# Sorted rows that carry x, the attention result and the gate, with expert steps that write the output

**Profiler page.** The page is one execution under the profiler, slowest core; times in us unless marked ns, Lnnn a source line. Parts: engine busy times, 40 slices in busy tenths (PEclk is TensorE's granted clock), DMA queues, the critical chain, the costliest instruction groups (busy, mean ns, idle before and its releaser), DMA issues.

```text
span 771.0 us, 19759 instructions
## 1 busy us (share of the span) xinstructions
PE 516.4 (67%) x5739; PEld 424.9 (55%) x5740; DVE 638.9 (83%) x1560; ACT 450.3 (58%) x1049; POOL 419.2 (54%) x490
## 2 busy tenths in 40 slices
PE   1234579999998889899102344667776898899500
PEld 0133357777777779788102231445555887798500
DVE  7999797887877889889399978788887898898566
ACT  3455258888885445445266665689986454444243
POOL 3666048888402565556436642888880555565523
PEclk9975699999999999999655555799999999999955
DMA  9319901111101222222343110111111222222195
GB/s 241 109 56 360 284 19 43 44 45 45 55 1 34 76 80 70 67 75 67 94 125 111 54 56 1 38 46 41 45 41 39 72 75 70 75 79 66 31 272 163
DMA packets 77750, 64.84 MB, mean 84 GB/s; under 512 B 7962, under 2 KB 69728, under 8 KB 77696
## 3 DMA queue, kind: packets, MB, share of 16 engines
q1 hardware_dynamic: 68608, 47.27, 21.7%
q0 software_dynamic: 9088, 16.88, 6.8%
HBM read 32.77 MB, written 33.18 MB: 86 GB/s over the span
## 4 chain that ended last, share of the span: by engine, by line
PE 43%; DVE 37%; issue 8%; ACT 7%; DMA 3%; POOL 1%; DVEq 1%; SPq 0%; ACTq 0%; POOLq 0%
PE bank L1170 13%; PE bank L1169 12%; PE bank L1171 11%; PE bank L1256 3%; DVE x_sb L781 3%; DVE stats L795 3%; DVE ss L1023 2%; PE bank L1356 2%; DVE w L263 2%; DVE h L1110 2%; DVE h L1112 2%; DVE nw_a L833 1%; DVE work L777 1%; ACT tv L543 1%; DVE mv L825 1%
## 5 line engine op out<-in xcount | busy, mean ns | idle before, releaser
L511 POOL DMA_INDIRECT experts_y<-prob,ids x156 | 155.2, 995 | 165.4 <-DVE prob L1117 138.8
L702 ACT ACTIVATE pt<-bank,b 128x256 f32<-128x256 f32 x312 | 122.6, 474 | 140.2 <-PE bank L1171 131.1
L500 POOL DMA_INDIRECT sorted_rows<-w_in,pos_io x128 | 125.2, 978 | 34.4 <-issue 33.9
L1169 PE MATMUL bank<-w,h 128*128 x624 | 122.8, 219 | 4.5 <-DVE h L1112 4.4
L1170 PE MATMUL bank<-w,h 128*128 x624 | 119.9, 220 | 0.2
L1171 PE MATMUL bank<-w,h 128*128 x624 | 119.8, 220 | 0.0
L1112 DVE TENSOR_TENSOR h<-pt,h 128x512 f16<-128x512 f32 x156 | 111.5, 715 | 5.4
L1169 PE MATMUL bank<-xgt,w 128*128 128x256 f16 x312 | 85.5, 274 | 1.7 <-DVE xgt L1099 1.7
L1171 PE MATMUL bank<-xgt,w 128*128 128x256 f16 x312 | 85.5, 274 | 0.0
L1170 PE MATMUL bank<-xgt,w 128*128 128x256 f16 x312 | 85.4, 274 | 0.0
L1110 DVE CAST h<-pt 128x512 f16<-128x512 f32 x156 | 74.1, 475 | 11.0 <-ACT pt L702 9.6
(11 more groups left out here) (219 smaller groups left out, 1667.4 us busy)
## 6 DMA issues: line engine op xcount, KB each, us to landing
sorted_rows<-h SPq DMA_DIRECT2D x2, 5031.0 KB, 25.4
xg<-sorted_rows SPq DMA_DIRECT2D x78, 129.0 KB, 2.2
h<-experts_y SPq DMA_DIRECT2D x10, 512.0 KB, 5.5
x_sb<-in_L_attn_x SPq DMA_DIRECT2D x8, 512.0 KB, 5.4
w_in<-in_L_ffn_w SPq DMA_DIRECT2D x16, 256.0 KB, 3.2
w_in<-in_L_ffn_W SPq DMA_DIRECT2D x16, 256.0 KB, 3.1
out<-x_sb SPq DMA_DIRECT2D x8, 512.0 KB, 4.0
experts_y<-prob,ids POOLq DMA_INDIRECT x156
```

The source lines that it names most:

```text
L500: g.indirect_dma_start(rows_d[l][:, :], bass.IndirectOffsetOnAxis(pos_io[:, p, k:k + 1], 0), row_io[:, p, k, :].bitcast(F16), None).then_i ...
L511: g.indirect_dma_start(y_d[l][:, :], bass.IndirectOffsetOnAxis(ids[:, s % 4, t:t + 1], 0), y_sb[:, s % 2, t, :], None, bounds_check=NT * P ...
L702: a.activation(h32[:, g, c * TS:c * TS + TS], bank[:, 2 + 2 * (r % 2) + g, c * TS:c * TS + TS], ACT.Gelu if l == 0 else ACT.Relu, bias=b1[ ...
L1169: pe.matmul(out, left(0), right(0), start=start, stop=False)
```

**Starting point.**

- median of 3 runs: 775.43 us (773.42 to 777.61)
- profiled execution: 772.8 us, span 771.0 us
- busy: PE, DVE, ACT, POOL: 516.4, 638.9, 450.3, 419.2 us
- chain that ended last: PE 43%, DVE 37%, issue 8%, ACT 7%, DMA 3%
- HBM read, written: 32.77 MB, 33.18 MB
- mean granted TensorE clock: 0.867

**Computes.**

```python
x = L0_attn_x                                   # (16, 512, 128)
xn = layernorm(x)
s = softmax_attention(xn, Wq, Wk, Wv)           # per sequence of 512
e = max(top2(xn @ gate_w + gate_b))             # one expert of 8
g = silu(2 * (gelu(xn @ w1[e] + b1[e]) @ w2[e] + b2[e]))
x = x + s * g
xn = layernorm(x)
q, k, v = split(xn @ W_qkv.T)                   # 16 heads of 8
q, k = softplus(l2norm(q)), softplus(l2norm(k))
s = (q @ (k.T @ v) * scale) / (q @ (sum(k) + 1e-6))
p = softmax(xn @ router_W + router_b); e = argmax(p)
g = silu(p[e] * (relu(xn @ W1[e] + b1[e]) @ W2[e] + b2[e]))
x = x + s * g
```

**Patch.** One SBUF tile `rows` now holds, for each token, its float16 halves, its number, its gate, x and a slot for the attention result. The scatter sends these rows straight from there, without a staging copy: 129 words in the first layer, all 386 in the second, where it therefore waits for the attention result of each block. In the second layer an expert step computes `x + s * silu(gate * y)` on the sorted rows and scatters it to the output; the final pass is gone. The bias of the second layer's second product is added by a matmul with ones. Half of the float16 casts of the hidden values go from VectorE to ScalarE, the copy of the indices goes to GpSimd, there are 6 load buffers in place of 4, and registers are loaded for 12 steps at a time. In the second norm stage all additions are on VectorE, the expert results are loaded one pair ahead instead of two, and the routing uses the weights' input buffer as scratch and so waits for the last weights.

```diff
-    ROW = 2 * D + 2
+    ID, GATE, X, ATT = D, D + 1, D + 2, 2 * D + 2
+    RW = 3 * D + 2
+    SENT = (D + 1, RW)
+    RING = 6
+    TURN = 2 * RING
...
-        x_sb = sb("x_sb", [P, NT, D], F32)
-        xn16 = sb("xn16", [P, NT, 2, D], F16)
-        slots = sb("slots", [P, NB + 2, K * D], F32)
+        rows = sb("rows", [P, NT, RW], F32)
...
             def choose(l, half):
 
                 S = L[l]
+                if l == 1:
+                    dve.wait_ge(S["w2_lo"], E)
...
             def scatter(l):
...
-                    st = L[l]["staged"]
-                    g.tensor_copy(pos_io[:, p, :], tiles(pos, b)).then_inc(st, 1)
-                    g.tensor_copy(row_io[:, p, :, 0:D], tiles(xn16, b).rearrange("p k h d -> p k (h d)").bitcast(U32)
-                                  ).then_inc(st, 1)
-                    g.tensor_copy(row_io[:, p, :, D:D + 1], tiles(token, b).unsqueeze(2)).then_inc(st, 1)
-                    pool.wait_ge(st, 3 * b + 3)
-                    carry(1)
-                    for k in range(K):
-                        g.indirect_dma_start(rows_d[l][:, :], bass.IndirectOffsetOnAxis(pos_io[:, p, k:k + 1], 0),
-                                             row_io[:, p, k, :].bitcast(F16), None).then_inc(L[l][f"scat{p}{k}"], 16)
+                for t in range(NT):
+                    if l == 1:
+                        pool.wait_ge(LIN["att"], t // K + 1)
+                    past(pool, L[l][f"scat{t % 4}"], 16 * (t // 4))
+                    g.indirect_dma_start(rows_d[l][:, :], bass.IndirectOffsetOnAxis(pos[:, t:t + 1], 0),
+                                         rows[:, t, 0:SENT[l]], None).then_inc(L[l][f"scat{t % 4}"], 16)
```

GpSimd in the experts' stage:

```diff
+                    past(pool, S[f"st{(s - 4) % RING}"], 32 * ((s - 4) // RING + 1))
+                    pool.wait_ge(S["xg_t"], s + 1)
+                    if l == 1:
+                        pool.wait_ge(S["y_v"], s + 1)
+                    g.tensor_copy(to.unsqueeze(2), xg[:, s % RING, :, ID:ID + 1].bitcast(U32)).then_inc(S["ids"], 1)
+                    pool.wait_ge(S["ids"], s + 1)
                     pool.wait_ge(S["y_v"], s + 1)
                     for t in range(2):
-                        g.indirect_dma_start(y_d[l][:, :], bass.IndirectOffsetOnAxis(ids[:, s % 4, t:t + 1], 0),
...
+                        g.indirect_dma_start((y_d, tokens_d)[l], bass.IndirectOffsetOnAxis(to[:, t:t + 1], 0),
+                                             y_sb[:, s % 4, t, :], None, bounds_check=NT * P - 1, oob_is_err=False
```

ScalarE in each expert step:

```diff
+                    past(act, S["down"], u - 1)
+                    act.wait_ge(S["h"], 4 * u + 4)
+                    a.activation(h16[:, r % 2, 0, 2:4, :].rearrange("p c n -> p (c n)"), h32[:, 1, :],
+                                 ACT.Copy).then_inc(S["h_hi"], 1)
+                def of_sum(u, r):
...
+                    act.wait_ge(S["down"], u + 1)
+                    past(act, S["y_v"], u - 1)
+                    y = bank[:, 6 + r % 2, 0:2 * D].rearrange("p (t d) -> p t d", t=2)
+                    for t in range(2):
+                        a.activation(act_y[:, r % 2, t, :], y[:, t, :], ACT.Silu,
+                                     scale=xg[:, r % RING, t, GATE:GATE + 1]).then_inc(S["act_y"], 1)
```

VectorE at the end of an expert step:

```diff
+                    if l == 0:
+                        dve.wait_ge(S["down"], u + 1)
+                        v.tensor_tensor(out, bank[:, 6 + r % 2, 0:2 * D].rearrange("p (t d) -> p t d", t=2),
+                                        b2_first[:, e, :].to_broadcast([P, 2, D]), ALU.add).then_inc(S["y_v"], 1)
+                        return
+                    dve.wait_ge(S["act_y"], 2 * u + 2)
+                    v.tensor_tensor(out, act_y[:, r % 2, :, :], rows_att, ALU.mult).then_inc(S["y_att"], 1)
+                    dve.wait_ge(S["y_att"], u + 1)
+                    v.tensor_tensor(out, out, rows_x, ALU.add).then_inc(S["y_v"], 1)
```

TensorE, second product:

```diff
+                        if l == 1:
+                            pe.matmul(out, ones16[:], b2_second[:, e, :].rearrange("p o d -> p (o d)"), start=True,
+                                      stop=False)
```

The final pass on ScalarE, and its loads and stores on SyncE:

```diff
-            def final():
-                for u in range(NU):
-                    y = y_last[u]
-                    if u in GATED:
-                        act.wait_ge(FIN["gated"], GATED.index(u) + 1)
-                        a.activation(y, y, ACT.Silu).then_inc(FIN["silu"], 1)
-                        continue
-                    act.wait_ge(*y_in(u))
-                    gates = unit(gate, u)
-                    for k in range(KU):
-                        last = a.activation(y[:, k, :], y[:, k, :], ACT.Silu, scale=gates[:, k:k + 1])
-                    last.then_inc(FIN["silu"], 1)
...
-            for u in range(NU):
-                load_y(1, u, y_last[u], y_in(u)[0])
-            for u in range(NU):
-                store(u)
```

More of the change, by code:

```diff
@@ L197, in build @@
         s_step = sem("s_step")
-        s_out = [sem(f"s_out{p}") for p in range(2)]
+        s_b2_16 = sem("s_b2_16")
+        s_b2_in = sem("s_b2_in")
+        s_b2_first = sem("s_b2_first")
+        B2_ZERO = 3
         NORM_STEPS = 2 * KU + 2 + 3 * NEWTON
@@ L213, in build, with xnt, att @@
                                             "qts", "out", "att"]}
[L214 to L226, removed]
+        def xnt(b):
+            if isinstance(b, int) and b == NB - 1:
+                v = xnt_last[:, :, :]
+            else:
+                v = rows[:, K * b + K:K * b + 2 * K, ATT:RW] if isinstance(b, int) else \
+                    rows[:, bass.ds(K * b + K, K), ATT:RW]
+            return v.bitcast(F16).rearrange("p k (h n) -> p h k n", h=2)
+        def att(b):
+            return tiles(rows, b)[:, :, ATT:RW]
         def tiles(t, b):
@@ L234, in unit, with unit_x, unit_hl @@
             return t[:, bass.ds(KU * u, KU)] if not isinstance(u, int) else t[:, KU * u:KU * u + KU]
[L236 to L248, removed]
+        def unit_x(u):
+            return unit(rows, u)[:, :, X:X + D]
+        def unit_hl(u):
+            return unit(rows, u)[:, :, 0:D].bitcast(F16).rearrange("p k (h d) -> p k h d", h=2)
         def unit_rows(t, u):
@@ L317, in _ @@
                 load_expert(0, e, 0, e, *weights)
-            with sp_.Fori(1, NJ - 1) as j:
+            for j in range(2, NJ):
                 for p in range(2):
-                    load_x(2 * j + 2 + p, j + 1, p)
+                    load_x(2 * j + p, j, p)
+            sp_.wait_ge(s_const, 5)
+            for j in range(1, NJ):
                 for p in range(2):
+                    fill_rows(0, 2 * j - 2 + p)
                     load_expert(0, 2 * j + p, j, p, *weights)
[L323 to L330, removed]
+            for part in range(PARTS):
+                fill_rows(1, part)
+            sp_.wait_ge(s_b2_16, 1)
+            sp_.dma_start(b2_d.rearrange("h e d -> e h d"), b2_16[:, :, :]).then_inc(s_b2_in, 16)
+            sp_.dma_start(b2_first[:, :, :].rearrange("p e d -> p (e d)"),
+                          eb2.rearrange("(o e) d -> o (e d)", o=1).to_broadcast([P, E * D])).then_inc(s_b2_first, 16)
+            sp_.wait_ge(s_b2_in, 16)
+            sp_.wait_ge(s_const, B2_ZERO)
+            sp_.dma_start(b2_second[0:2, :, :], b2_d).then_inc(s_b2_in, 16)
             def experts(l):
@@ L359, in load_y @@
[L359 to L369, removed]
+                if l == 0:
+                    for zeroed in s_zeroed:
+                        sp_.wait_ge(zeroed, 16 * PARTS)
@@ new lines, in experts @@
+                for i in range(4):
+                    sp_.wait_ge(L[l][f"scat{i}"], 16 * NT // 4)
+                for s in range(RING):
+                    step(s, 0, s)
+                with sp_.Fori(1, MT // RING) as j:
+                    for r in range(RING):
+                        step(RING * j + r, j, r)
+                for s in range(MT // RING * RING, MT):
+                    step(s, s // RING, s % RING)
+                for r in range(RING):
+                    sp_.wait_ge(L[l][f"st{r}"], 32 * len(range(r, MT, RING)))
@@ L371, in _, with load_y @@
+            def load_y(j):
+                for p in range(2):
+                    past(sp_, L[1]["added"], 2 * j + p - 1)
+                    u = 2 * j + p
+                    sp_.dma_start(y_back[:, p, :, :], y_d[u * KU * P:(u + 1) * KU * P].rearrange("(k p) d -> p k d", p=P)
+                                  ).then_inc(L[1][f"y_in{p}"], 16)
             experts(0)
             weights = (fw1, fw2)
-            for j in range(2):
-                load_pair(j)
+            load_y(0)
             for e in range(2):
@@ L376, in _ @@
                 load_expert(1, e, 0, e, *weights)
-            with sp_.Fori(1, NJ - 1) as j:
-                load_pair(j + 1)
+            for j in range(1, NJ):
+                load_y(j)
                 for p in range(2):
                     load_expert(1, 2 * j + p, j, p, *weights)
-            for p in range(2):
-                load_expert(1, E - 2 + p, NJ - 1, p, *weights)
```

(129 more changed lines are left out.)

248 lines of the change are left out of this document (108 added, 140 removed).

**Forecast.** The prediction took loads, then VectorE, to bound the final pass and TensorE the steady expert step (3.39 us). Sum: 775.4 - 37 + 10 + 3 + 5 + 3 - 3 - 4 = 752.4; predicted 752 us, between 738 and 766.

**Effect.** The edit cost 1.0% of the run time.

The changed kernel took 783.95 us (median of 4 runs, 783.29 to 785.38) beside 776.52 us for the kernel before (4 runs): 1.0104 times as long, interval 1.0067 to 1.014.

What follows compares the result with a forecast made beforehand.

Steps and rivals of the forecast that it cites:

- The final pass goes, 37 us: End of the program: removing the final pass takes 38.7 us off, the last expert step adds some 1.5 us; net 37 us less.
- Waiting for the last weights, 3 us: Before the first routing stage in the second norm stage: waiting for the last weights adds 3 us.
- The scatter that now waits for the attention result, 10 us: Start of layer 2's experts: the last four scatters, their landing and a load follow the last attention result, about 10 us more.
- 3 us for the clock: Start of layer 2's experts: TensorE, idle meanwhile, may fall to its lower clock level and restart there, 3 us more.
- The expert steps, 5 us more: Layer 2's experts: moved casts, activations and bias matmuls make all engines nearly as long as the step; 5 us for 39 steps.
- the strongest way to slower, steps of 4.5 us: Layer 2's experts: ScalarE and VectorE in one chain stretch steps from 3.4 to 4.5 us, about 790 us; slower given 0.04.
- Fewer register loads, 3 us less: Expert steps: fewer register-load gaps, about 2 us each, now every 12 steps, take off 3 us.
- Work that no longer runs beside VectorE, 4 us less: GpSimd's staging copies and additions no longer run beside VectorE, which takes off 4 us.

**Why the forecast of a gain was wrong.**

**The main cause.** The change made the kernel 1.04% slower (776.52 to 783.95 us) because it took only 27 us off the end of the program and put waits between engines elsewhere that cost more. Three of them are no part of the idea: the index copy on GpSimd, the expert results read back one pair ahead instead of two, and the routing's scratch in the weights' input buffer. With only the index copy put back on VectorE the kernel took 765.94 us, with only the read-back two pairs ahead 772.76 us, with only the scratch elsewhere 779.12 us, and with all three 748.63 us, 35.3 us less than the changed kernel and 3.3% less than the kernel before. The fourth belongs to the idea: rows that carry the attention result can be sent only when it exists. Without it in the rows the kernel took 770.84 us, 13.1 us less. (The changed kernel was not measured again beside these runs; the kernel before was some 1.8 us faster there, so that each difference to the changed kernel may be some 2 us off.)

**The final pass goes, 37 us (forecast).** In direction right, in size not: from the last sum to the end it was 43.0 us before and 16.0 after, 27 us less. I took the last scatter as issued 2.1 us behind the last sum, as it had been. In the changed kernel it is issued 8.1 us behind it, since GpSimd is some two steps late; that is 6 of the 10 us missing. With the index copy on VectorE it is 2.2 us again, and the end takes 10.1 us, 33 less than before. The other 4 us are the program's own end: from the issue of the last scatter to the end of the program 7.9 us pass in the changed kernel and in all its versions above, of which I had counted only the landing (2.1 us). The forecast took off everything from the landing to the end, which some of this had to replace.

**The index copy was booked only where it left.** This is the step that failed most dearly: 18.0 us. I credited VectorE with the copy (0.16 us each) and did not price it on GpSimd, where it is 0.2 to 0.75 us and stands between two scatters, so that a pause of 0.8 us follows in place of 0.3. Two scatters took 2.6 us of a step of 3.4 (3.1 between the register loads). With the copy it is 3.25 us at least, and the mean of all scatters in the second layer, 78 in 136.7 us, is 3.5 us a step. An engine with at most 0.8 us of slack per step was filled up, in both layers: in the second it had waited for VectorE's sums for 40 us behind the first step, and now waits some 3 us. The backlog showed where the next stage waits for the last scatter. The page before showed a quiet engine (54% busy), but that is a mean over all stages, and the pauses between scatters aren't counted as busy.

**The late read-back was in the diff and in no term of the sum.** Two bodies of the norm stage went from 18.0 to 24.3 us. The load takes 5.1 us, and VectorE waited 5.4 us in each of the two; it was issued at 416.26 though its buffers had been free since 403.0, because it stood in SyncE's order behind weight loads that wait for GpSimd. Read back two pairs ahead, the bodies took 18.9 us and the kernel 11.2 us less. The additions that moved from GpSimd to VectorE were not the cause: they stayed on VectorE in that run.

**Waiting for the last weights, 3 us (forecast).** The trace shows a wait of 13.7 us, and the run without it gained 4.8 us. A wait in the trace is not its price: without it two of the operations behind it ran beside GpSimd's subtractions (470.42 to 475.20) and took 1.91 and 2.24 us in place of 0.43 each, and the last logits had to be waited for anyway. The forecast was near the price. The Trainium skill, page "Trainium Architecture — The Big Picture", section "What this means for kernel authors", says that within the engine side of SBUF only VectorE and GpSimd share ports and exclude each other there; these durations agree with it, and no run here tests it by itself.

**The scatter that now waits for the attention result, 10 us, and 3 us for the clock (forecast).** Right in kind and in order, and near in sum: 13.2 us from the last result (612.65) to the first tile (625.86) in place of 10. The three missing us are mostly a backlog: two scatters of the block before were still to go, so that the last four started 2.7 us late (615.34). Then came three times 1.27 us to the last issue, 2.65 for the landing, 0.5 to the load and 3.6 of the load's 3.9. The clock was at its lower level (0.50 to 0.52) while TensorE was idle and at 1.00 again from 632, some 7 us after the restart. The run without the attention result in the rows kept it at 1.00, and its steps took 1.7 us less, with narrower rows too; so the 3 us are not borne out, and what the clock alone costs stays open. The Trainium skill, page "DMA: Bandwidth & Descriptors", section "Anatomy of one DMA — SWDGE (gpsimd) path", gives 2.0 us plus the bytes at 436 GB/s; for 128 rows of 1544 bytes that is an estimate of 2.45 us, and the trace has 2.65, so it agrees within 0.2.

**The expert steps, 5 us more (forecast), and the strongest way to slower, steps of 4.5 us.** The second layer's steps took 139.4 us for 39 in place of 136.2, and 136.5 with the three waits taken away. The casts, activations and bias matmuls that moved into the step cost almost nothing: between two register loads the steps are 3.1 us apart in both kernels. ScalarE and VectorE in one chain did not set their length. The kernel came out slower by another way than the one I had named. For the first layer's experts I had no term. There a step between register loads went from 3.14 to 3.0 us, and with the three waits taken away the stretch takes 135.3 us in place of 141.0; in the changed kernel the backlog turned this gain into 4.3 us more.

**Fewer register loads, 3 us less (forecast).** Not borne out. In the second layer the steps that load registers stand out from the others by 1.9 to 2.3 us four times before (5.04, 5.40, 5.41 and 5.05 us from sum to sum, the others 3.12). In the changed kernel it is twice, but by 4.0 and 4.8 us (7.09 and 7.93). Loading for 12 steps at once took about as long in all as loading for 8.

**Work that no longer runs beside VectorE, 4 us less (forecast).** From the first reduction of the routing to the last attention result it was 11.2 us less, of which 5.0 is the first half of the routing, run while GpSimd was idle since it had been waited for. With the wait taken away again the stretch is 136.0 us, 3.5 less than before. That fits the staging copies that are gone from this stretch, but no run puts them back alone.

**Added up.** The terms came to -23 us; the medians show +7.4 and the two spans +10.2. By the stretches of the spans, forecast and then measured: the end -37 and -27.1; the second norm stage +3 and +26.4; routing and attention of the second layer -4 and -11.2; the start of its experts +10 and +13.3; their steps +5 (5 for the work, 3 for the clock, 3 off for the registers) and +3.2; the first layer's experts nothing and +4.3; the stretch before them nothing and +1.4. The norm stage is the largest miss: without the late read-back it is 11.2 us shorter, without the wait for the weights 12.5, of which the next stretch takes back 7.8.

**What to carry to other kernels.**

When a small operation moves to a "free" engine, price it there in the engine's own cycle, with the pauses between its instructions: slack per step is step time less the whole cycle, and a stage that ends on that engine's queue pays for the backlog at once. When buffers are dropped or reused, follow each load in the issue order of its queue: a prefetch that is one item later can stand behind waits of another stream. And a forecast that removes a stage should be checked against every other line of the diff, since changes of placement made on the way (three here, worth 35 us) can outweigh the idea itself.

**What the runs showed of the hardware.**

The time that GpSimd needs to issue an indirect DMA of 128 rows did not depend on the width of the rows: the median is 969 ns with 516 bytes per row before, and in the changed kernel 958 ns with 516 bytes (first layer) and 960 ns with 1544 (second), each followed by 0.30 us to the next where nothing is waited for. The landing took 2.4 us and 2.7 us in the median.

```profile
L466 POOL DMA_INDIRECT sorted_rows<-rows,pos x128: 953/959/1155, 107.4 to 619.1; - x128
```

A GpSimd copy of 128 x 2 words between two such issues takes about 1 us (0.2 us for itself, 0.8 us until the next issue starts) where 0.3 us would pass without it, so it adds 0.7 us to a cycle of 2.6. The same copy is 0.16 us on VectorE. The fill of the row buffers grew from 10 to 20 MB and kept the DMA engines over 90% busy from some 60 to 117 us (the DMA line of the page); the first expert tile came 1.4 us later.
